# Where the front of a state-space and attention kernel puts its fillers, its row products and the parts of exp

**Profile.** How to read it: one execution, slowest core, us unless ns; L and a number is a source line. 1 busy time by engine, 2 the same in 40 slices (tenths; PEclk the granted TensorE clock), 3 DMA queues, 4 the chain that set the end, 5 groups by cost and what they waited for, 6 DMA issues and landing times.

```text
span 343.9 us, 6819 instructions; the slowest of 8 cores (341.1 to 344.1 us)
## 1 busy us (share of the span) xinstructions
PE 327.3 (95%) x2705; PEld 290.0 (84%) x2705; DVE 245.2 (71%) x390; ACT 210.1 (61%) x400; POOL 94.3 (27%) x109
## 2 busy tenths in 40 slices
PE   6769889999899999999999999999999999999996
PEld 5437768899898999899899889989989988788984
DVE  6998739657689379378648937947874867798913
ACT  3976656256797188268648718836873857767410
POOL 2989992102240052023023104302401412000000
PEclk9996999999999999999999999999999999999999
DMA  6960057976345535725653563572555343672203
GB/s 133 303 179 2 6 186 227 268 270 213 126 127 181 183 125 184 243 74 171 195 173 125 172 198 122 185 226 81 169 173 185 115 156 124 201 224 98 90 0 122
DMA packets 16719, 54.46 MB, mean 158 GB/s; under 512 B 2096, under 2 KB 3632, under 8 KB 16688
## 3 DMA queue, kind: packets, MB, share of 16 engines
q1 hardware_dynamic: 15872, 51.41, 47.9%
q0 software_dynamic: 816, 2.62, 2.3%
HBM read 50.88 MB, written 2.10 MB: 154 GB/s over the span
## 4 chain that ended last, share of the span: by engine, by line
PE 89%; DVE 7%; issue 1%; DMA 1%; ACT 0%; DVEq 0%; POOL 0%
PE acc L989 14%; PE acc L991 13%; PE acc L990 13%; PE proj L989 11%; PE proj L991 11%; PE proj L990 11%; PE score L1110 4%; PE pair L754 2%; PE turn L1119 2%; PE pair L777 1%; PE turn L989 1%; PE turn L990 1%; PE turn L991 1%; DVE weights L447 1%; DMA head<-in_head 1%
## 5 line engine op out<-in xcount | busy, mean ns | idle before, releaser
L1356 DVE TENSOR_TENSOR wl<-raw,wh 128x1024 fp32r<-128x1024 f32 x90 | 108.1, 1221 | 10.9 <-ACT wh L1194 10.5
L1194 ACT ACTIVATE wh<-raw 128x1024 fp32r<-128x1024 f32 x90 | 93.2, 1055 | 19.5 <-PE acc L991 17.3
L989 PE MATMUL proj<-xh,wh 128*128 128x256 f32 x336 | 95.9, 285 | 0.0
L990 PE MATMUL proj<-xl,wh 128*128 128x256 f32 x336 | 93.5, 278 | 0.0
L991 PE MATMUL proj<-xh,wl 128*128 128x256 f32 x336 | 93.5, 278 | 0.0
L990 PEld LDWEIGHTS proj<-xl,wh 128*128 128x128 f32 x336 | 63.4, 189 | 0.4
L989 PEld LDWEIGHTS proj<-xh,wh 128*128 128x128 f32 x336 | 63.2, 188 | 0.4
L991 PEld LDWEIGHTS proj<-xh,wl 128*128 128x128 f32 x336 | 63.3, 188 | 0.0
L1261 ACT ACTIVATE prob<-prob,stat 128x128 f32<-128x128 f32 x64 | 24.9, 391 | 54.3 <-DVE stat L1460 54.3
L989 PE MATMUL acc<-wh,oh 128*128 128x512 f32 x128 | 50.9, 397 | 0.0
L991 PE MATMUL acc<-wh,ol 128*128 128x512 f32 x128 | 50.3, 393 | 0.0
(11 more groups left out here) (212 smaller groups left out, 485.3 us busy)
## 6 DMA issues: line engine op xcount, KB each, us to landing
raw<-in_stream SPq DMA_DIRECT2D x92, 512.0 KB, 3.8
qsc<-qsc SPq DMA_DIRECT2D x4, 256.0 KB, 4.0
h_rows<-hx POOLq DMA_DIRECT2D x8, 128.0 KB, 3.1
h<-h_rows POOLq DMA_DIRECT2D x2, 512.0 KB, 11.3
out<-h SPq DMA_DIRECT2D x3, 256.0 KB, 2.5
bias<-in_bias POOLq DMA_DIRECT2D x1, 512.0 KB, 14.1
out<-h SPq DMA_DIRECT2D x2, 128.0 KB, 1.9
steps<-in_steps SPq DMA_DIRECT2D x1, 200.0 KB, 4.7
```

What stands on the lines that cost most here:

```text
L989: mm(out, wah, bh, start=start, stop=False)
L990: mm(out, wah, bl, start=False, stop=False)
L1194: nc.scalar.activation(dst, src, ACT.Copy).then_inc(done, 1)
L1356: v.tensor_tensor(dst, src, hi.bitcast(F32), ALU.subtract).then_inc(done, 1)
```

**Starting point.**

| what | value |
|---|---|
| profiled execution | 346.19 us |
| its span, slowest core | 343.9 us on the page's core (341.1 to 344.1 over the cores) |
| PE busy | 327.3 us, 95% |
| DVE busy | 245.2 us, 71% |
| ACT busy | 210.1 us, 61% |
| POOL busy | 94.3 us, 27% |
| PE of the chain that ended last | 89% |

**Computes.**

```python
# front: the S4D kernel, x is the complex C of shape (16, 128, 64)
dt = exp(log_dt); A = -exp(inv_A_real) + 1j * A_imag; dtA = A * dt
Cc = B * C * (exp(dtA) - 1) / A
h = 2 * einsum('chn,hnl->chl', Cc, exp(dtA[:, :, None] * arange(1024))).real   # (16, 128, 1024)
# then, with 32 query heads and 8 key heads of 128, rotary tables, scaled and masked scores
h = h + attention(layernorm(h), wq, wk, wv, wo)
h = h + layernorm(h) @ W.T + bias + lora(layernorm(h), A, Bf, coeffs * scales)
```

**Modification.** The assignment of jobs to PSUM pairs changes, so that pair 3 holds only one of the row jobs, and fillers go there and between other jobs. GpSimd waits for the weights before its first row product and makes seven rows; VectorE makes the eighth, out of PSUM, where ScalarE leaves its magnitude. The real and imaginary part of exp(dtA) - 1 are now formed by GpSimd, with the square by ScalarE; `totals()` comes after `left(0, 0)`; `turn_weights` waits for fewer reads.

```diff
--- before.py
+++ after.py
@@ -53,12 +53,12 @@
 LEFT_COUNT = (2, 4, 6, 8)
 NMAG = 4
 PICK_BANKS = (0, 0, 0, 0, 0, 1, 0, 1)
-POOL_ROWS = tuple(range(NCHK))
-JOB_PAIRS = (0, 1, 2, 3, 0, 1, 2, 3, 0, 1, 2, 3, 0, 1, 2, 0)
-LATE_PAIRS = {4: 1, 5: 0, 6: 1, 7: 0}
+POOL_ROWS = tuple(range(NCHK - 1))
+JOB_PAIRS = (0, 1, 2, 0, 1, 2, 0, 1, 2, 3, 0, 1, 2, 0, 1, 2)
+LATE_PAIRS = {4: 0, 5: 1, 6: 0, 7: 1}
 DVE_ROWS = tuple(k for k in range(NCHK) if k not in POOL_ROWS)
 EARLY_SPLITS = 2
-WARM = (12, 8, 3, 3, 3)
+WARM = (12, 3, 3, 4, 7, 4, 4, 5, 3, 1)
 GAP = 5824 + 1024
 GRAIN, LINE, OFFSET = 32, 128, 64
 MAGIC = 12582912.0
@@ -211,7 +211,8 @@
     terms_ready, total_ready = sem("terms_ready"), sem("total_ready")
     means_ready, means_kept = sem("means_ready"), sem("means_kept")
     square_ready, inverse_ready, f_ready = sem("square_ready"), sem("inverse_ready"), sem("f_ready")
-    negative_ready = sem("negative_ready")
+    negative_ready, half_squared = sem("negative_ready"), sem("half_squared")
+    em_ready, e_ready = sem("em_ready"), sem("e_ready")
     weights_ready, w_turned = sem("weights_ready"), sem("w_turned")
     first_half = sem("first_half")
     qsc_ready, q_swapped = sem("qsc_ready"), [sem(f"q_swapped{i}") for i in range(QPARTS)]
@@ -272,7 +273,9 @@
             return pair_ps[JOB_PAIRS[MAG_JOB + k]] if k < EARLY_MAGS else pair_ps[LATE_PAIRS[k]]
 
         def mag_of(k):
-            return mag[:, k % NMAG]
+            if k in POOL_ROWS:
+                return mag[:, k % NMAG]
+            return rate_pair(k)[:].rearrange("q z x -> q (z x)")
 
         def wait_row(eng, k):
             if k in POOL_ROWS:
@@ -419,7 +422,7 @@
             settle(e)
             for x in (1.0 / 6, 0.5, 1.0):
                 link(horner_step(x))
-            link(v.copy_predicated(em, below[:], lim2))
+            v.copy_predicated(em, below[:], lim2).then_inc(em_ready, 1)
 
 
             mag_rows = [x.rearrange("q (i y) a -> q i (y a)", i=NQ) for x in (qsc[:, 0], qmag[:])]
@@ -433,15 +436,10 @@
                 v.tensor_tensor(mag_rows[0][:, two, half:], mag_rows[0][:, two, half:], mag_rows[1][:, two, half:],
                                 ALU.mult).then_inc(qsc_ready, 1)
 
-            dve.wait_ge(small_sin, 3)
-            c1, s1, sh, er, ei = (t[:, i, :] for i in (2, 6, 7, 8, 9))
-            count(v.scalar_tensor_tensor(sh, sh, -2.0, sh, ALU.mult, ALU.mult))
-            count(v.scalar_tensor_tensor(ei, em, 1.0, s1, ALU.add, ALU.mult))
-            link(v.tensor_tensor(er, em, c1, ALU.mult))
-            n = count(v.tensor_tensor(er, er, sh, ALU.add))
+            er, ei = t[:, 8, :], t[:, 9, :]
             dve.wait_ge(f_ready, 1)
+            dve.wait_ge(e_ready, 2)
             v.tensor_tensor(w4[:, 0], f[:, 0:2], pair_of_channels(ei), ALU.mult)
-            settle(n)
             link(v.tensor_tensor(w4[:, 1], f[:, 0:2], pair_of_channels(er), ALU.mult))
             v.tensor_tensor(weights[:, 0], w4[:, 1, 0], w4[:, 0, 1], ALU.subtract)
             v.tensor_tensor(weights[:, 1], w4[:, 1, 1], w4[:, 0, 0], ALU.add).then_inc(weights_ready, 1)
@@ -479,9 +477,9 @@
                                 result_ps[k % 2][:, 0:CG * NP].rearrange("q (g p) -> q g p", p=NP), means,
                                 ALU.add).then_inc(h_read, 1)
 
-            totals()
             dve.wait_ge(w_turned, 1)
             left(0, 0)
+            totals()
             left(1, 0)
             left(0, 1)
             dve.wait_ge(means_kept, 1)
@@ -499,6 +497,7 @@
             left(1, 3)
             centred(4)
             x_low(3)
+            row(7)
             centred(5)
             x_low(4)
             centred(6)
@@ -563,6 +562,15 @@
                 pool.wait_ge(job_read, max(mag_job(k), ROW_JOB + k) + 1)
                 g.tensor_tensor(waves[:, k], mag_of(k), waves[:, k], ALU.mult).then_inc(row_pool, 1)
 
+            em, c1, s1, sh, er, ei = (t[:, i, :] for i in (3, 2, 6, 7, 8, 9))
+            pool.wait_ge(em_ready, 1)
+            pool.wait_ge(small_sin, 3)
+            g.tensor_tensor(ei, em, s1, ALU.mult)
+            link(g.tensor_tensor(er, em, c1, ALU.mult))
+            g.tensor_tensor(ei, ei, s1, ALU.add).then_inc(e_ready, 1)
+            pool.wait_ge(half_squared, 1)
+            g.tensor_tensor(er, er, sh, ALU.subtract).then_inc(e_ready, 1)
+
             pool.wait_ge(decay_ready, 2)
             pool.wait_ge(small_sin, 5)
             g.tensor_tensor(far_im, far_mag, far_sin, ALU.mult)
@@ -572,6 +580,7 @@
             link(g.tensor_tensor(terms[:, 1], f[:, 1], channels(far_im), ALU.mult))
             g.tensor_tensor(terms[:, 2], terms[:, 0], terms[:, 1], ALU.subtract).then_inc(terms_ready, 1)
 
+            pool.wait_ge(weights_ready, 1)
             for k in POOL_ROWS:
                 row(k)
             pool.wait_ge(total_ready, 1)
@@ -587,7 +596,7 @@
 
             def magnitude(k):
                 act.wait_ge(job_ready, mag_job(k) + 1)
-                if k >= NMAG:
+                if k in POOL_ROWS and k >= NMAG:
                     wait_row(act, k - NMAG)
                 a(mag_of(k), rate_pair(k)[:].rearrange("q z x -> q (z x)"), ACT.Exp).then_inc(job_read, 1)
 
@@ -615,6 +624,8 @@
             a(s1, vturn, ACT.Sin, scale=TWO_PI_LOW).then_inc(small_sin, 1)
             a(sh, vturn, ACT.Sin, scale=TWO_PI_LOW / 2).then_inc(small_sin, 1)
             a(c1, c1, ACT.Sin, bias=half_pi, scale=-TWO_PI_LOW).then_inc(small_sin, 1)
+            act.wait_ge(small_sin, 2)
+            a(sh, sh, ACT.Square, scale=math.sqrt(2.0)).then_inc(half_squared, 1)
             act.wait_ge(far_ready, 1)
             a(far_sin, far_turn, ACT.Sin, scale=TWO_PI_LOW).then_inc(small_sin, 1)
             a(far_cos, far_abs, ACT.Sin, bias=half_pi, scale=-TWO_PI_LOW).then_inc(small_sin, 1)
@@ -783,36 +794,43 @@
                 for _ in range(n):
                     mm(out, x, x, start=True, stop=True)
 
-            def fill(times, n):
-
-                before = [m for m in range(n) if JOB_PAIRS[m] == JOB_PAIRS[n]]
-                pe.wait_ge(job_read, max(before) + 1)
+            def fill(times, pair, read=0):
+
+                if read:
+                    pe.wait_ge(job_read, read)
                 for _ in range(times):
-                    mm(pair_ps[JOB_PAIRS[n]][:, 0, :], magic[:, 0:P], plus[:, cols_p], start=True, stop=True)
+                    mm(pair_ps[pair][:, 0, :], magic[:, 0:P], plus[:, cols_p], start=True, stop=True)
 
             pe.wait_ge(in_head, 16)
             warm(WARM[0], head[:, 0:P], turn_ps[:, 0:P])
             pe.wait_ge(steps_ready, 2)
             pe.wait_ge(rates_ready, 1)
             q_rates()
-            for k in range(EARLY_MAGS):
-                row_rates(k)
-            fill(WARM[1], Q_JOB)
+            row_rates(0)
+            fill(WARM[1], 3)
+            row_rates(1)
+            fill(WARM[2], 3)
+            row_rates(2)
+            fill(WARM[3], 3)
+            row_rates(3)
+            fill(WARM[4], 3)
             pe.wait_ge(turns_ready, 1)
             pe.wait_ge(minus_ready, 1)
             q_turns()
+            fill(WARM[5], 3)
             row_turns(0)
-            fill(WARM[2], ROW_JOB + 2)
+            fill(WARM[6], JOB_PAIRS[ROW_JOB + 2], Q_JOB + 1)
             row_turns(2)
-            fill(WARM[3], ROW_JOB + 4)
+            fill(WARM[7], JOB_PAIRS[ROW_JOB + 4], ROW_JOB + 1)
             row_turns(4)
-            fill(WARM[4], ROW_JOB + 6)
             pe.wait_ge(in_ident, 16)
-            pe.wait_ge(job_read, ROW_JOB + 4)
+            pe.wait_ge(job_read, ROW_JOB + 2)
             turn_weights()
+            fill(WARM[8], JOB_PAIRS[ROW_JOB + 6], ROW_JOB + 4)
             row_turns(6)
             spread_means()
             row_rates(4)
+            fill(WARM[9], LATE_PAIRS[5], ROW_JOB + 7)
             result(0)
             result(1)
             row_rates(5)
```

**Effect.** New time over old: 1.0143, so slower.

The changed kernel is slower: ratio 1.0143 to the kernel before, 95% interval 1.0082 to 1.0204, about 5 us. Its timed median is 353.17 us (lowest 352.82), the profiled execution took 352.82 us, where the one before took 346.19. The plain medians (353.17 and 358.2 us) can't be compared, since in more of the executions of the kernel before the cores of one die ran at a lower clock; this ratio and all that follow leave such executions out.

What follows compares the result with a forecast made beforehand. TensorE, 95% busy from 50 us, was taken as the bound, so an earlier values start counts fully. 0.6 + 0.9 + 0.3 - 0.3 = 1.5 us, from a level of 346.2 to 348.4, gave 346.0 us, range 342.5 to 349.5.

Steps and rivals of the forecast that it cites:

- TensorE is full from the values on: From 50 us TensorE is 95% busy and untouched, so moving the values' start (49.08 us) reaches the end one for one.
- the weights come 2 us earlier: Front: holding GpSimd's rows until the weights are written starts weight turning and the first left product some 2 us earlier.
- `total_by` behind the first left product: Front, VectorE: moved there, it meets a GpSimd row again for between 0 and 2.2 us; 1.1 us was charged.
- the way to the other side: Slower case: `total_by` meets a full row, the clock falls, VectorE's row costs 1.2 us; 349 us, no separate chance given.
- 0.6 us for the first results: End of the front: the first results were to start about 0.6 us earlier than 29.18 us.
- the fillers would give the first results the full clock: First 128 result matmuls, 3.13 us at granted clock 0.60: fillers in the gaps bring full clock, saving 0.9 us.
- the row on VectorE costs 0.3 us: Later in the front: the row costs up to 1.2 us in a chain with about 0.9 slack; 0.3 us charged.
- earlier magnitudes give 0.3 back: Late magnitudes come earlier and return about as much as VectorE's row costs, entered as 0.3 us.

**Why the prediction was wrong.**

The prediction was 346.0 us (342.5 to 349.5), half a per cent faster; measured were 353.17 us and a ratio of 1.0143.

TensorE stopped there for 0.3 to 2.8 us, on the path to the values, and on the cores where it stopped long the values began at the lower clock (0.50 from 52 to 58 us on the slowest core). With the same filling time in 11 fewer records the stop was gone, the values started at 49.37 us for 51.44, and the ratio fell from 1.0143 to 1.0031.

Point by point:

- That TensorE is full from the values on, so that what moves their start reaches the end: right from the spread of the variance on, some 14 us into the values; from there before and after run alike. That the change touches nothing there was wrong: through the clock the first part of the values took 15.26 us on average for 13.82.
- That the weights come 2 us earlier, since VectorE was held by a GpSimd row: right in mechanism, wrong in size. I read it from one core. `weights` took 2.4 us on two of the eight cores before (1 and 5); on the other six GpSimd started its row after the weights (on core 0: weights at 22.82 in 0.28 us, the row at 23.38). The mean gain was 0.73 us. With `totals()` put back in front it didn't reach the first left product, which then started at 26.3 us on average, as before (26.1), since `total_by` met the first row there and took 1.63 us. No run holds the rows back until `total_by` is written.
- That `total_by` behind the first left product would cost half of its 2.2 us: wrong. It met a GpSimd row nearly in full on every core (2.06 to 2.08 us, where a row takes 2.35) and ended at 28.81 us on average for 26.17, and the second left product stood behind it. Putting `totals()` back alone moved the first result from 30.35 to 28.75 us and the ratio from 1.0143 to 1.0094; with the fillers also in fewer records the same edit moved it from 1.0031 to 0.9933. The Trainium skill (SBUF — State Buffer, section SBUF: two separate sides) describes the read and write port that VectorE shares with GpSimd as a lock held for a whole instruction; the 2.08 us for what takes 0.3 agree. In the prediction this stood as the way to the other side, with 349 us; it came true and was not the larger part. The forecast's 0.6 us for the first results also doesn't follow from its own terms, since 2 less 1.1 is 0.9.
- That the fillers would give the first results the full clock, worth 0.9 us: they did not, for want of the order above. While TensorE waited 2.10 us for `total_by`, no filler ran, and the 128 records took 2.8 to 3.6 us on six cores. With `totals()` first they took 1.99 on all eight. The step failed because it added the clock to a sum in which the wait was still there.
- That the row on VectorE costs 0.3 us, and that earlier magnitudes give 0.3 back: neither is separated. With both faults mended the results after the first 128 records take 14.5 us on average for 14.1 before, so a net cost of that size may be there.
- What was not in the sum at all, and is the step that failed most: the length of TensorE's program. The fillers were charged nothing, and the stops at its block ends cost 1.7 us in the last pick and 1.4 in the values' clock on average. The timeline of before already had such stops, as idle time "issue" of 0.51 and 0.80 us ahead of two groups between 41 and 46 us, and I passed over them.

With both faults mended, the fillers in fewer records and `totals()` first, the ratio was 0.9933, some 2 us faster than before, so two side effects worth some 7 us had hidden a gain. That it is about the 1.5 us of the forecast is partly luck: the first results started no earlier (28.61 us for 28.53), only their clock gave what was forecast (1.99 us for 2.94), the values started 0.5 us earlier on average, and the rest comes from single cores that fell behind in some executions of the kernel before and no longer do. Which part of the change stops that was not tested.

**What to carry to other kernels.**

Filler matmuls are instructions too, and move everything behind them against the block ends of the program; where TensorE shows "issue" idle at the same records on all cores, here 126 or 127 matmul records apart, with a packet on the instruction queue just before it goes on, count where the next one falls, and keep it off a chain that everything waits for, above all while large loads are in flight. Few long filler matmuls shift it less than many short ones. Before moving a small two-input VectorE operation, look at what GpSimd will be doing at its new place, and read such a wait on all cores, not on the page's core alone.

**What the runs showed that I had not expected.**

- The length of the stop follows the loads: 0.34 to 2.81 us in the last pick with two weight loads of 512 KB in flight, 0.34 to 0.88 with them held back (one execution). The transfer itself takes about 1 us either way; it is its start that is late. The Trainium skill (Runtime: NRT & Kernel Launch, Instruction fetch mechanics) calls the cost of such a boundary mostly hidden; here it was not.
- A stop can cost more than itself: after 2.81 us of standing still on core 3 the values took 16.55 us to the spread for 13.82, 2.7 us more; after 0.34 to 0.62 us (cores 1, 2 and 5 of the changed kernel) nothing. The length alone doesn't decide it: with the loads held back a stop of 0.61 us was followed by a loss of 1.6 us on one core and by none on two others, and with `totals()` first one of 1.44 us by none.
- Five warm-up matmuls fewer at 3 us made the turns 3.7 us later at 15: TensorE stood still for 1.77 us before the rates and then ran its fillers at 0.48 us each for 0.27, while the column of the granted clock showed 1.00 (core 1, 12 to 16 us). There the matmuls' own durations tell the level, not the column.
- In the kernel before, the clock had already fallen in the first 20 us on core 0 (0.60 from 12 to 16 us), and not on the page's core, so the cores disagreed by up to 2.5 us on when the turns start.
